# One root for all feature tiles, centred and clipped features, and a mean taken by TensorE during block 0

### Which function is being tuned?

```
h = relu(layernorm(x))                       # over the 128 features, eps 1e-5
e = leaky_relu(h @ a[:128] + (h @ a[128:]).T, 0.01)      # 8192 x 8192
x = x + softmax(where(adj > 0, e, -9e15), axis=1) @ h
h = relu(layernorm(x))
x = x + (adj==1) @ (h @ w1) + (adj==2) @ (h @ w2) + (adj==3) @ (h @ w3) + bias
```

### Which lines change?

The features are no longer normalised in the prologue: ScalarE (56 tiles) and VectorE (8 tiles) only subtract the mean and clip at zero. Since the root is positive, relu((x - m) / s) = relu(x - m) / s, and 1/s goes into the scores (`hc = raw * rstd`) and into the weights (`srcs`); the 129th column holds the deviation instead of ones. One root for all 64 tiles is taken late. VectorE works through the statistics and dots in a fixed order, with five dots instead of six. GpSimd no longer sums: it issues its 36 first loads in a row and clears `seen`. The mean comes from 128 small matmuls of two columns inside block 0, four per unit, against the reciprocals of the weights, a sum and one more matmul at the start of block 1, where `finish(0)` moves from position 2 to 4. The rank copy is gone (its factor is one), the row of ranks is copied in two halves by ScalarE, and the first mask is written in two halves, of which TensorE waits for the first alone. Checks of the score range move to a reduction that GpSimd already does. The first load of x for the residual comes after the prologue, and that of `a_rows` is issued by ScalarE's queue.

```diff
-BY_DVE = (2, 5, 7, 10, 13, 15)
+BY_DVE = (3, 6, 9, 14, 15)
 BY_PE = [k for k in range(NCH) if k not in BY_DVE]
 NPE = len(BY_PE)
 PARTS = [slice(0, 2), slice(2, 4), slice(4, LC)] + [slice(g * LC, (g + 1) * LC) for g in range(1, NLC)]
-PE_RUNS = [(0, 1), (3, 4), (6, 6), (8, 9), (11, 12), (14, 14)]
+PE_RUNS = [(0, 2), (4, 5), (7, 8), (10, 12), (13, 13)]
+NEASED = 14
+DVE_ORDER = [("stats", 0), ("stats", 1), ("stats", 2), ("stats", 3), ("dot", 3), ("stats", 4), ("stats", 5), ("dot", 6),
+             ("stats", 6), ("dot", 9), ("stats", 7)]
...
-                fetch(0)
-                for c in range(NLC + 2):
-                    if c < NLC:
-                        act.wait_ge(biased0, c + 1)
-                        nc.scalar.activation(std0[:, span(c)], var0[:, span(c)], ACT.Sqrt).then_inc(rooted0, 1)
-                    if c == NLC - 1:
-                        nc.scalar.activation(warm[:, :], std0[:, 0:1], ACT.Exp, scale=0.0).then_inc(warmed, 1)
-                    if 1 <= c <= NLC:
-                        act.wait_ge(shifted0, c)
-                        for t in range((c - 1) * LC, c * LC):
-                            nc.scalar.activation(h[:, t, 0:D], h[:, t, 0:D], ACT.Relu, bias=shift0[:, t:t + 1],
-                                                 scale=rstd0[:, t:t + 1]).then_inc(normed0, 1)
-                    if c >= 2:
-                        for k in range((c - 2) * KC, (c - 1) * KC):
-                            if k in BY_PE:
-                                m = BY_PE.index(k)
-                                act.wait_ge(turned0, m + 1)
-                                if m >= 2:
-                                    act.wait_ge(scored, m - 1)
-                                nc.scalar.activation(hT[:, m % 2, :], bank[:, m % 2, :], ACT.Copy).then_inc(hT_ready0, 1)
-                act.wait_ge(bounded, 2)
+                def transfer(k):
+                    m = BY_PE.index(k)
+                    act.wait_ge(turned0, m + 1)
+                    if m >= 2:
+                        act.wait_ge(scored, m - 1)
+                    nc.scalar.activation(hT[:, m % 2, :], bank[:, m % 2, :], ACT.Copy).then_inc(hT_ready0, 1)
+
+                act.dma_start(rise[:, 1, 0:2 * D], a_rows.partition_broadcast(P)).then_inc(across_in, 16)
+                act.wait_ge(warmed, 1)
+                nc.scalar.activation(warm[:, :], warm[:, :], ACT.Sqrt).then_inc(warmed, 1)
+                for k in range(NEASED):
+                    act.wait_ge(centred0, k // KC + 1)
+                    for t in range(k * CH, (k + 1) * CH):
+                        nc.scalar.activation(h[:, t, 0:D], h[:, t, 0:D], ACT.Relu, bias=away[:, t:t + 1]
+                                             ).then_inc(eased, 1)
+                    if k >= 2 and k - 2 in BY_PE:
+                        transfer(k - 2)
+                transfer(NEASED - 2)
+                act.wait_ge(biased0, 1)
+                nc.scalar.activation(std0[:, :], var0[:, :], ACT.Sqrt).then_inc(rooted0, 1)
+                transfer(NEASED - 1)
+                act.wait_ge(warmed, 2)
+                nc.scalar.activation(warm[:, :], warm[:, :], ACT.Exp).then_inc(warmed, 1)
+                act.wait_ge(bounded, 1)
                 nc.scalar.activation(src[:, :], off[:, :], ACT.Exp).then_inc(exped, 1)
                 nc.scalar.activation(grown[:, 1, :], off[:, :], ACT.Exp, scale=SLOPE - 1.0).then_inc(exped, 1)
+                act.wait_ge(bounded, 2)
                 nc.scalar.activation(grown[:, 0, :], srise[:, :], ACT.Exp, scale=1.0 - SLOPE).then_inc(exped, 1)
                 weigh_values(0)
-                act.wait_ge(risen, 1)
-                nc.scalar.activation(rise[:, 0, 0:512], bank[:, 4, :], ACT.Copy).then_inc(rise_out, 1)
+                for k in range(2):
+                    act.wait_ge(risen, k + 1)
+                    nc.scalar.activation(rise[:, 0, k * 512:(k + 1) * 512], bank[:, 4 + k, :], ACT.Copy
+                                         ).then_inc(rise_out, 1)
+                fetch(0)
...
-                nc.gpsimd.memset(both_ones[:, :], 1.0).then_inc(wide_one, 1)
-                nc.gpsimd.memset(nth[:, :], 1.0 / N).then_inc(wide_one, 1)
-                pool.dma_start(rise[:, 1, 0:2 * D], a_rows.partition_broadcast(P)).then_inc(across_in, 16)
+                nc.gpsimd.memset(ones[:, :], 1.0).then_inc(wide_one, 1)
+                nc.gpsimd.memset(seen[:, :], 0).then_inc(unseen, 1)
                 pool.dma_start(wt[:, :], w1).then_inc(w_in, 16)
                 pool.dma_start(bcol[:, :], bias.unsqueeze(1)).then_inc(b_in, 16)
-                for c in range(NLC):
-                    pool.wait_ge(normed0, (c + 1) * LC)
-                    now = h[:, span(c), 0:D]
-                    if c == 0:
-                        nc.gpsimd.tensor_copy(total[:, :, :], now).then_inc(totalled, 1)
-                    else:
-                        pool.wait_ge(totalled, c)
-                        nc.gpsimd.tensor_tensor(total[:, :, :], total[:, :, :], now, ALU.add).then_inc(totalled, 1)
-                    for n in range(4 * c, 4 * c + 4):
-                        load(n)
-                for n in range(4 * NLC, KEPT):
+                for n in range(KEPT):
                     load(n)
-                pool.wait_ge(weighted, 2 * LC)
-                for k in range(2):
-                    pool.wait_ge(totalled, NLC + k)
-                    many = 4 >> k
-                    nc.gpsimd.tensor_tensor(total[:, 0:many, :], total[:, 0:many, :],
-                                            total[:, many:2 * many, :], ALU.add).then_inc(totalled, 1)
-                pool.wait_ge(ended, 3)
+                pool.wait_ge(ended, 5)
...
+                        if n == 0 and jj == 0:
+                            for k in range(2):
+                                at = slice(k * 512, (k + 1) * 512)
+                                dve.wait_ge(rise_out, k + 1)
+                                nc.vector.scalar_tensor_tensor(
+                                    out=both[:, 0, 0, at, :].rearrange("p w k -> p (w k)").bitcast(F32),
+                                    in0=rise[:, 0, at], scalar=ranks[:, 1, j:j + 1], in1=a8[:, 0, at].bitcast(U8),
+                                    op0=ALU.max, op1=ALU.mult).then_inc(masks_ready if k else half_ready, 1)
+                            continue
...
+                def stats_of(c):
+                    dve.wait_ge(loaded[c], 16)
+                    for t in range(c * LC, (c + 1) * LC):
+                        nc.vector.bn_stats(out=stats0[:, t, :], in_=h[:, t, 0:D]).then_inc(counted0, 1)
+                    for t in range(c * LC, (c + 1) * LC):
+                        dve.wait_ge(counted0, t + 1)
+                        nc.vector.bn_aggr(out=mv0[:, t, :], in_=stats0[:, t, :]).then_inc(averaged0, 1)
+                    dve.wait_ge(averaged0, (c + 1) * LC)
+                    nc.vector.tensor_scalar(away[:, span(c)], mv0[:, span(c), 0], -1.0, None,
+                                            ALU.mult).then_inc(centred0, 1)
+
+                nc.vector.memset(warm[:, :], 0.0).then_inc(warmed, 1)
+                for what, k in DVE_ORDER:
+                    if what == "stats":
+                        stats_of(k)
+                    else:
+                        dot(k)
+                nc.vector.tensor_scalar(var0[:, :], mv0[:, :, 1], EPS, None, ALU.add).then_inc(biased0, 1)
+                for t in range(NEASED * CH, NT):
+                    nc.vector.tensor_scalar(h[:, t, 0:D], h[:, t, 0:D], mv0[:, t, 0:1], 0.0, ALU.subtract,
+                                            ALU.max).then_inc(eased_late, 1)
+                dot(NEASED)
+                dve.wait_ge(rooted0, 1)
+                nc.vector.reciprocal(rstd0[:, :], std0[:, :]).then_inc(inverted0, 1)
+                nc.vector.tensor_copy(h[:, :, D], std0[:, :]).then_inc(columned, 1)
+                dot(NCH - 1)
                 dve.wait_ge(scored, NPE - 1)
                 for first, last in PE_RUNS[:-1]:
                     take(first, last)
-                dot(BY_DVE[-1])
                 dve.wait_ge(scored, NPE)
                 take(*PE_RUNS[-1])
                 dve.wait_ge(taken, len(PE_RUNS))
                 dve.wait_ge(dotted, len(BY_DVE))
-                dve.wait_ge(unseen, 2)
-                nc.vector.tensor_scalar(nh2[:, :], h2c, -1.0, None, ALU.mult).then_inc(ended0, 1)
-                nc.vector.reduce_max(ends0[:, 0:1], h2c, AX).then_inc(ended0, 1)
-                dve.wait_ge(ended0, 2)
-                nc.vector.reduce_max(ends0[:, 1:2], nh2[:, :], AX).then_inc(ended0, 1)
+                dve.wait_ge(inverted0, 1)
+                dve.sem_inc(dve_step, 1)
...
+                nc.vector.tensor_tensor(hc[:, :, :], raw[:, :, :], rstd0[:, :].unsqueeze(1).to_broadcast([P, 2, NT]),
+                                        ALU.mult).then_inc(ended0, 1)
+                dve.wait_ge(ended0, 1)
```

(150 more changed lines are left out.)

10 lines of the change are left out of this document (removed).

### What did one profiled run look like?

The page is one execution under the profiler, slowest core; times in us unless marked ns, Lnnn a source line. Parts: engine busy times, 40 slices in busy tenths (PEclk is TensorE's granted clock), DMA queues, the critical chain, the costliest instruction groups (busy, mean ns, idle before and its releaser), DMA issues.

```text
span 1269.2 us, 33378 instructions
## 1 busy us (share of the span) xinstructions
PE 1215.7 (96%) x14728; PEld 967.5 (76%) x14728; DVE 934.6 (74%) x1279; ACT 131.0 (10%) x336; POOL 165.5 (13%) x284
## 2 busy tenths in 40 slices
PE   3589989999999999999999999999999999999997
PEld 3589989989988898888888888888888554444443
DVE  7799998898889779777977796778766544463322
ACT  5574011001001000100010001000100100000000
POOL 5431111111111111111111111100000000000000
PEclk9999999999999999999999999999999999999999
DMA  9999999999999999999999998741100572963402
GB/s 197 108 148 166 167 182 175 167 190 175 169 186 173 154 142 169 150 133 135 162 135 111 98 120 88 68 42 52 35 35 2 183 282 82 364 233 133 169 31 68
DMA packets 105750, 177.05 MB, mean 139 GB/s; under 512 B 8592, under 2 KB 41424, under 8 KB 105600
## 3 DMA queue, kind: packets, MB, share of 16 engines
q0 software_dynamic: 38992, 75.19, 55.7%
q1 hardware_dynamic: 39504, 79.74, 18.2%
q10 hardware_dynamic: 27104, 19.93, 5.1%
HBM read 326.31 MB, written 49.84 MB: 296 GB/s over the span
## 4 chain that ended last, share of the span: by engine, by line
PE 75%; DVE 2%; issue 0%; ACT 0%; DVEq 0%
PE fp_bank L1442 18%; PE fp_bank L1414 14%; PE fp_bank L1394 14%; PE fp_bank L1392 13%; PE fp_bank L1396 13%; DVE fp_seen L1125 1%; PE fp_bank L1432 1%; PE fp_bank L1468 1%; PE fp_bank L1424 0%; DVE fp_both L1105 0%; DVE fp_xin L1147 0%; DVE fp_xin L1152 0%; DVE fp_ef L1363 0%; ACT fp_values L923 0%; DVE fp_ef L1368 0%
## 5 line engine op out<-in xcount | busy, mean ns | idle before, releaser
L1105 DVE SCALAR_TENSOR_TENSOR fp_both<-fp_rise,fp_ranks,fp_a 128x1024 f32<-128x1024 f32 x512 | 631.4, 1282 | 155.6 <-issue 154.4
L1392 PE MATMUL fp_bank<-fp_ef,fp_both 128*128 128x129 f16 x4096 | 716.3, 220 | 9.4 <-DVE fp_both L1105 5.7
L1394 PE MATMUL fp_bank<-fp_ef,fp_both 128*128 128x129 f16 x4096 | 716.7, 223 | 0.0
L1396 PE MATMUL fp_bank<-fp_ef,fp_both 128*128 128x129 f16 x4096 | 716.1, 219 | 0.0
L1392 PEld LDWEIGHTS fp_bank<-fp_ef,fp_both 128*128 128x128 f16 x4096 | 397.7, 97 | 24.5 <-issue 11.4
L1394 PEld LDWEIGHTS fp_bank<-fp_ef,fp_both 128*128 128x128 f16 x4096 | 400.1, 98 | 13.1
L1396 PEld LDWEIGHTS fp_bank<-fp_ef,fp_both 128*128 128x128 f16 x4096 | 408.8, 100 | 0.0
L1031 POOL DMA_DIRECT2D fp_a<-in_adjG x256 | 135.7, 531 | 659.2 <-DMA fp_a<-in_adjG 216.1
L1414 PE MATMUL fp_bank<-fp_a,fp_values 128*128 128x512 fp8e4 x896 | 211.6, 379 | 0.0
L1442 PE MATMUL fp_bank<-fp_a,fp_values 128*128 128x512 fp8e4 x832 | 184.4, 381 | 0.0
L1442 PEld LDWEIGHTS fp_bank<-fp_a,fp_values 128*128 128x128 f16 x832 | 81.5, 98 | 95.0 <-issue 1.1
(11 more groups left out here) (112 smaller groups left out, 405.6 us busy)
## 6 DMA issues: line engine op xcount, KB each, us to landing
fp_a<-in_adjG POOLq DMA_DIRECT2D x256, 256.0 KB, 36.0
a_scratch<-fp_a SPq DMA_DIRECT2D x144, 256.0 KB, 30.0
fp_a<-a_scratch SPq DMA_DIRECT2D x52, 512.0 KB, 6.0
fp_both<-a_scratch SPq DMA_DIRECT2D x20, 512.0 KB, 6.7
fp_values<-in_x SPq DMA_DIRECT2D x8, 512.0 KB, 7.9
fp_xin<-in_x ACTq DMA_DIRECT2D x8, 512.0 KB, 26.6
x_scratch<-fp_xin ACTq DMA_DIRECT2D x8, 512.0 KB, 26.7
fp_ef<-x_scratch POOLq DMA_DIRECT2D x2, 2048.0 KB, 18.5
```

Source lines behind the costliest of these rows:

```text
L1105: nc.vector.scalar_tensor_tensor(out=both[:, n % MASKS, jj, :, :].rearrange("p w k -> p (w k)").bitcast(F32), in0=rise[:, i % 2, :], scala ...
L1392: nc.tensor.matmul(acc(i, t), hi, ef[:, j, 0, :], start=fresh, stop=False, skip_group_check=True)
L1394: nc.tensor.matmul(acc(i, t), hi, ef[:, j, 1, :], start=False, stop=False, skip_group_check=True)
L1396: last = nc.tensor.matmul(acc(i, t), lo, ef[:, j, 0, :], start=False, stop=False, skip_group_check=True)
```

### What were the times without the change?

| | before |
|---|---|
| median of 3 runs | 1272.05 us (1270.35 to 1272.07) |
| profiled execution | 1272.37 us, span 1269.2 us |
| granted TensorE clock | 0.996 |
| busy: TensorE, VectorE, ScalarE, GpSimd | 1215.7, 934.6, 131.0, 165.5 us |
| matmuls of the masks, L1392 to L1396 | 3 x 4096, 716 us each line (overlapping) |
| chain that ended last | TensorE 75%, VectorE 2% |
| ScalarE copies of transposed features to `hT` (L980) | ten, 0.58 us each |

### What did the forecast say?

It took VectorE to bound the kernel until the first mask and TensorE from its first weighing matmul; -17.5 + 7.1 = -10.4 us, with 1 us back for later features, gave 1262.5 us, range 1257 to 1268.

### Faster or slower?

New time over old: 0.9939, so faster.

The changed kernel takes 1264.06 us in the median of 13 runs, the kernel before 1271.46 us in 13 runs beside them. The ratio is 0.9939, with a 95% interval from 0.9926 to 0.9952. The profiled execution of after is one of the two quick ones, 1256.79 us with a span of 1255.1, so its trace shows 14.1 us of gain (1269.2 less 1255.1) and not the 7.4 of the median.

What follows compares the result with a forecast made beforehand.

Steps and rivals of the forecast that it cites:

- 17.5 us gained in the prologue: Before block 0: TensorE's first weighing matmul was to start near 49.2 us, 17.5 us sooner.
- 7.1 lost to small matmuls: In block 0: net cost of 128 added two-column matmuls, 7.3 us plus 0.5 in the slow stretch, less 0.7 for the old mean.
- 1 lost to later features: In the prologue: features were to land later because all adjacency loads start at once, costing 1 us.
- the sums in half a sentence: In the prologue: it said only that GpSimd's sums are gone, giving this no size of its own.
- Its statement that VectorE bounds the old prologue: Before the first mask at 63.87 us: VectorE, sharing the features with ScalarE, was said to bound the kernel.
- The start of the mask stage: After the prologue: TensorE, waiting for half a mask (0.65 us) instead of two, was to start near 49.2 us.
- 42 for the last take of scores: At the prologue's end: VectorE's chain was summed as 6.3 + 20.8 + 12.3 + 2.5 = 42 us, instead of about 55.9.
- That TensorE sets the pace of block 0 from its first matmul: In block 0: TensorE paces at 2.97 us a unit, VectorE staying ahead at 2.5 to 2.8; an earlier start reaches the end.
- The price of the small matmuls: In block 0: each two-column matmul with its fresh 128x128 load was priced like its neighbours at 57 ns, 7.3 us.
- Its rival: In the prologue: adjacency loads halve the last 2 MB of features' rate, VectorE starves some 13 us, 1275 us; chance of slower 0.02.

### Why was the prediction right in its total and not in its terms?

The forecast was 1262.5 us, from 17.5 us gained in the prologue, 7.1 lost to small matmuls and 1 lost to later features. The median is 1264.06 us against 1271.46, a ratio of 0.9939 (0.9926 to 0.9952): 7.4 us gained. The quick executions gained 14.1 us, and most lost about 7 of them again.

**The main cause of the gain** is that VectorE gets to its first mask 15.9 us sooner, 47.93 instead of 63.87 us. Up to its last take of scores it needs, from the first features on, 33.7 instead of 49.5 us, and the two timelines show what went away:

- GpSimd's interference: in the kernel before, six VectorE operations beside a GpSimd sum are stretched by 6.5 us in all, one from 0.17 to 2.81 us. This part is shown by a run: with GpSimd's eight sums over the features put back unused, the loads issued between them, the first mask came at 55.59 us, 7.7 us later, and the span of the trace was 1264.9 us instead of 1255.1, as another sum stretched a pair of masks by 1.9. In the median that kernel took 1267.1 us.
- Waits of VectorE for features, for ScalarE and for TensorE's scores: 5.0 us, of which 0.4 are left.
- One dot product group of 2.4 us and a clearing of 0.9 us. The rest, 1.4 us, is small steps per group, less eight late clips.

The last two groups, from order, single root and fewer dots, are read from the timelines and were not taken apart by a run. The forecast passed over the sums in half a sentence and got their effect only because it built the new prologue from undisturbed durations. Its statement that VectorE bounds the old prologue missed the 5.0 us of waits in the same way.

**The start of the mask stage** was put at 49.2 us and came at 48.78, 18.0 us sooner than before. Summing VectorE's chain from rows of undisturbed operations gave 42 for the last take of scores; it was 40.9.

**That TensorE sets the pace of block 0 from its first matmul** was the step that failed first. A unit is 48 full-width matmuls and needs two masks of VectorE. The first seven units go at the pace of VectorE's masks: in the changed kernel TensorE waits for them, the last time for 1.00 us before the eighth unit at 72.76 us. Waiting for half a mask instead of two let TensorE start 2.0 us sooner after the first mask began, and those 2.0 us were lost in such waits: of the 18.0 us, 16.1 were left at the eighth unit (88.85 us before). From there TensorE does set the pace.

**The price of the small matmuls** was put at 57 ns each, 7.3 us, by taking a weight load to cost what a whole neighbour of 129 columns costs, and 7.1 with two small corrections. They cost 2.5 us, a third. With 124 of the 128 left out, the eighth unit began at the same time, 72.74 us, and block 0 ended at 142.18 us instead of 144.71. So those ahead of the eighth unit disappeared in TensorE's waits, and the 100 behind its start cost 25 ns each. The old mean, four matmuls at 119.28 us in the kernel before, gave back 0.5 us. The sum of the quick executions is then 16.1 - 2.5 + 0.5 = 14.1 us, as measured.

**Later features** were allowed 1 us. The slower executions, eleven of thirteen, took 1263.2 us or more, 6 us and more above the quick ones, and the runs point to features. GpSimd now issues its adjacency loads from 15.6 us on without a pause, 3 us after the last load of features. If features are still under way when the adjacency data starts to flow, they crawl. With the loads issued 2.2 us sooner, on another chip, all ten times were 1261.4 us or more, and the trace of one of 1264.1 shows the last group of features landing 25.8 us after its issue instead of 8.9 and VectorE waiting 7.31 us for it. With the loads held until the features had landed, all four times were 1255.3 to 1257.0 us, which alone could be chance, as four of six executions of the changed kernel on that chip were quick as well; with the loads spaced by the sums, all six lay within 2.5 us. So a shift of 2.2 us is enough to lose the quick level. No trace of a slower execution of the changed kernel itself was had: that it is the same wait rests on the same time and on these shifts, and is likely but not shown. What the one execution of 1270.1 us lost stays open.

The forecast came close to the median by luck, because errors cancelled: 7.1 us charged for matmuls that cost 2.0 net of the old mean, against 1 charged for features that cost about 7, and 1.4 us more of the earlier start counted (17.5) than reached the eighth unit (16.1). Its rival, features halved in rate and 1275 us, named the mechanism with another size; 2.2 us of shift brought the kernel to 1280 in four of ten.

The Trainium skill, SBUF — State Buffer, section "SBUF: two separate sides", says that GpSimd and VectorE, the latter in certain modes or with two inputs from SBUF, take a shared pair of ports as an exclusive lock for a whole instruction, so that the one that comes second is fully blocked. The runs agree in the end of the hold: a VectorE operation of 0.17 us took 4.04 and ended with GpSimd's sum. The start does not follow from it: this operation began at 21.34 us, 1.8 us ahead of the sum as the profile has it (23.11), while GpSimd was issuing loads. The Trainium skill, DMA: Bandwidth & Descriptors, section "SWDGE vs HWDGE vs iDMA", says that a DMA engine goes round its queues in turn and changes at packet boundaries. With six adjacency loads issued at 2 us, among the first features, the kernel took 1336.5 us, and the rates measured there are in line with it, 96 to 26 GB/s with packets of 1.8 and 0.5 KB on average; no run varied the packet size.

### What carries over to other kernels?

When a pacing operation is removed, ask what it paced: here sums that nobody would miss also kept a stream of large-packet loads away from the last small-packet ones, and with one wait on the landed features all four executions measured took 1255.3 to 1257.0 us. An engine that "also computes something off the path" can be on it through another engine's stretched operations; compare the duration of the same tiny operation with and without it. Before a sooner start of one engine is counted as gain, check that the engine that feeds it comes sooner by as much; if not, it is lost in waits. And price a narrow matmul from a trace that has one, not from a wide one.

### What did the runs show of the hardware?

- A 128x128 f16 weight load with a two-column matmul costs about 25 ns of TensorE's time between full ones (100 of them 2.5 us), less than half of the 57 ns of a 129-column matmul.
- With up to twelve adjacency loads in flight a stream of features gets 26 GB/s, and the total is about 122; ahead of the adjacency loads about 290 are moved. Alone the adjacency loads move 107 GB/s.
- A series of load issues by GpSimd (twelve in 6.4 us) did not by itself stretch a small VectorE operation by more than 0.2 us; an issue series with a sum behind it did, 4.04 us for 0.17.
- TensorE's first weighing matmuls stand 108 ns apart, later ones 57, as at the lower and the upper level of its clock. In the kernel before, the slow stretch lasts 5.5 us (66.75 to 72.23), in three traces of the changed kernel 2.9 us (48.78 to 51.7), 2.6 us (49.05 to 51.7) and 5.0 us (48.79 to 53.78). In the 20 us before the first of these matmuls TensorE was busy for 8.9 us in the kernel before and for 15.2 to 15.3 us in the other three, so its busy time does not tell 2.6 from 5.0. The windows of the profile give a granted clock of 1.00 in the slow stretches too. The length did not matter here: the eighth unit began at 72.76, 73.04 and 72.74 us.
